# One more gathered tile per round of eight blocks fetched row by row in a message-passing layer

**Profiler page.** The page is one execution under the profiler, slowest core; times in us unless marked ns, Lnnn a source line. Parts: engine busy times, 40 slices in busy tenths (PEclk is TensorE's granted clock), DMA queues, the critical chain, the costliest instruction groups (busy, mean ns, idle before and its releaser), DMA issues.

```text
span 3883.7 us, 55690 instructions
## 1 busy us (share of the span) xinstructions
PE 2404.5 (62%) x10672; PEld 2073.2 (53%) x10672; DVE 1730.4 (45%) x1976; ACT 134.2 (3%) x248; POOL 2916.1 (75%) x3047
## 2 busy tenths in 40 slices
PE   6575656666655666666666666666666666665655
PEld 4475545555544555555555555555555555555544
DVE  6565544443443444443344344344344444455444
ACT  6300000000000000000000000000000000000000
POOL 7777767777777777777777777777777777777776
PEclk9787777766678776766677776767776677778777
DMA  8233332222222222222222222222222222333322
GB/s 226 92 81 94 88 82 79 81 85 79 79 86 79 79 87 79 79 87 79 79 82 84 79 79 87 79 79 87 79 79 87 80 79 90 94 115 109 113 82 68
DMA packets 174185, 342.75 MB, mean 88 GB/s; under 512 B 83543, under 2 KB 95623, under 8 KB 173515
## 3 DMA queue, kind: packets, MB, share of 16 engines
q0 software_dynamic: 97248, 199.36, 18.4%
q1 hardware_dynamic: 57877, 125.02, 10.1%
q10 hardware_dynamic: 18774, 15.81, 1.6%
HBM read 327.11 MB, written 12.81 MB: 88 GB/s over the span
## 4 chain that ended last, share of the span: by engine, by line
POOL 44%; issue 22%; PE 15%; DMA 7%; SPq 6%; DVE 4%; ACT 1%; ACTq 0%; POOLq 0%; DVEq 0%
POOL rows L462 22%; POOL x_all L462 22%; PE pre L545 8%; PE seg L598 4%; SPq L349 4%; DMA rows<-table,index 3%; DMA x_all<-table,index 2%; DVE rows L1033 1%; DVE x_all L1033 1%; SPq L345 1%; DMA attrs<-in_attr 1%; PE spare L643 1%; ACT rows L814 1%; PE pre L566 1%; PE spare L613 1%
## 5 line engine op out<-in xcount | busy, mean ns | idle before, releaser
L545 PE MATMUL pre<-w_attr_sb,attrs 128*128 128x256 f32 x3126 | 1309.6, 590 | 1353.2 <-DVE rows L1033 642.5
L462 POOL DMA_INDIRECT x_all<-table,index x1493 | 1430.7, 958 | 455.5 <-issue 444.8
L462 POOL DMA_INDIRECT rows<-table,index x1474 | 1416.2, 961 | 470.5 <-issue 434.3
L545 PEld LDWEIGHTS pre<-w_attr_sb,attrs 128*128 128x128 f32 x3126 | 882.5, 297 | 1580.3 <-DVE rows L1033 654.5
L1033 DVE TENSOR_TENSOR x_all<-pre,x_all 128x1024 f32<-128x1024 f32 x192 | 234.9, 1223 | 956.2 <-DMA x_all<-table,index 766.7
L1033 DVE TENSOR_TENSOR rows<-pre,rows 128x1024 f32<-128x1024 f32 (+1 forms) x190 | 232.0, 1221 | 927.8 <-DMA rows<-table,index 808.3
L598 PEld LDWEIGHTS seg<-space,rows 128*128 128x128 f32 x3178 | 470.9, 226 | 27.6 <-DVE rows L1152 4.9
L598 PEld LDWEIGHTS seg<-space,x_all 128*128 128x128 f32 x3072 | 468.8, 231 | 23.4
L598 PE MATMUL seg<-space,rows 128*128 128x80 f32 x3178 | 448.6, 303 | 5.1 <-DVE rows L1152 4.5
L598 PE MATMUL seg<-space,x_all 128*128 128x80 f32 x3072 | 444.0, 308 | 0.0
L1087 DVE TENSOR_REDUCE h_space<-space 128x240 f32<-128x1920 f32 x130 | 438.1, 3370 | 0.0
(11 more groups left out here) (83 smaller groups left out, 540.5 us busy)
## 6 DMA issues: line engine op xcount, KB each, us to landing
attrs<-in_attr SPq DMA_DIRECT2D x130, 768.0 KB
x_all<-table SPq DMA_DIRECT2D x3008, 0.5 KB
rows<-table SPq DMA_DIRECT2D x2816, 0.5 KB
rows<-table ACTq DMA_DIRECT2D x2688, 0.5 KB
x_all<-table ACTq DMA_DIRECT2D x2496, 0.5 KB
x_all<-table,index POOLq DMA_INDIRECT x1493, 2.5
rows<-table,index POOLq DMA_INDIRECT x1474
table<-rows SPq DMA_DIRECT2D x25, 224.0 KB
```

The costliest lines, as they stand in the source:

```text
L462: pool.indirect_dma_start(slot_rows(j)[:, t, :], None, source, bass.IndirectOffsetOnAxis(index[0:EDGES, j, t:t + 1], 0))\
L545: return pe.matmul(columns(j, q, PAIR)[:, two * 2 * D:(two + 1) * 2 * D], attrs[:, j % 2, start:start + EDGES], w_attr_sb[:, :], start=Tru ...
```

**Old kernel.**

- time, median of 3: 3878.33 us (3877.43 to 3883.27)
- profiled execution: 3885.44 us, span 3883.7 us
- POOL (GpSimd) busy: 2916.1 us, 75%
- PE (TensorE) busy: 2404.5 us, 62%
- DVE (VectorE) busy: 1730.4 us, 45%
- ACT (ScalarE) busy: 134.2 us, 3%
- chain that ended last: POOL 44%, issue 22%, PE 15%, DMA 7%, SPq 6%, DVE 4%
- DMA: 342.75 MB, mean 88 GB/s

**Reference program.**

```python
h = jnp.maximum(_layernorm(x, axis=-1), 0.0)
row, col = src, dst
m_in = jnp.concatenate([h[row], edge_attr], axis=1)
m = jax.nn.relu(m_in @ msg_w1 + msg_b1)
messages = m @ msg_w2 + msg_b2
aggregated = jax.ops.segment_sum(messages, col, num_segments=x.shape[0])
u_in = jnp.concatenate([h, aggregated], axis=1)
u = jax.nn.relu(u_in @ upd_w1 + upd_b1)
return x + u @ upd_w2 + upd_b2
```

**Change tried.** Slot 0 joins the slots whose last tile is fetched row by row. This holds for blocks 8, 16, and so on up to 112; blocks 120 and 128 belong to the last rounds, with `SINGLE_LATE` as before. The fetches of a round are spread over its eight steps, so their places move as well: 28 sets of 16 rows per engine and round instead of 24.

```diff
-SINGLE = (5, 6, 7, 1, 2, 3)
+SINGLE = (5, 6, 7, 0, 1, 2, 3)
 SINGLE_LATE = (5, 7, 2)
```

**Estimate beforehand.** The prediction took GpSimd's back-to-back gathers to bound the edge-block stage: 3878.3 - 17.6 us for 14 gathers + 2.5 us for longer gathers = 3863.2 us. It predicted 3863 us, range 3857 to 3872.

**Outcome.** The edit cost 0.94% of the run time.

The changed kernel took 3915.81 us (median of 6, 3911.96 to 3917.85) against 3878.9 us of the kernel before (median of 6): ratio 1.0094, interval 1.0081 to 1.0107. It is 37 us slower. The profiled executions are 30 us apart (spans 3913.7 and 3883.7 us); most of the rest is that the execution profiled before, at 3885.44 us, was 6.5 us above the median of its kernel.

What follows compares the result with a forecast made beforehand.

Steps and rivals of the forecast that it cites:

- GpSimd sets the time and issues its gathers back to back, one per 1.26 us; VectorE and TensorE have room.: Edge-block stage: gathers of 0.96 us plus 0.30 us gap bound the time; VectorE waits 501 us of 1000 for rows.
- 14 gathers of 1.26 us are taken away, 17.6 us.: Blocks 8, 16, ... 112: one gather fewer in each, every one worth one spacing of GpSimd, 17.6 us saved.
- 64 fetches take SyncE 24.7 us and fit in its block of 29 us: SyncE's queue, seven slots: with 2 us around them the fetches fit, so attribute loads aren't held up.
- the pause of 9.8 us ahead of an attribute load: SyncE's queue before the change: 18.5 us of a 30.9 us block go to 48 fetches, then it waits 9.8 us.
- The strongest way to a loss: Steps of 64 fetches: SyncE exceeds 29 us, 14 rounds each lose over 1.3 us, about 3880 us; within 0.2% had 0.12.
- Gathers get longer by 0.001 us each while more rows are fetched, which gives back 2.5 us.: All 2,590 gathers: an estimated 0.001 us more on each would be 2.6 us, taken as 2.5 us lost.
- equal mean gathers of 0.955 us: Middle (six fetched tiles a round) against 3500 to 3700 us (three): same gather time, read as no dependence on the fetches.

**Why the prediction was wrong.**

The kernel was forecast to gain about 15 us and lost 37. The main cause is one stall near the start, and it comes from SyncE's queue. At the start GpSimd is some blocks ahead of the engines behind it. Until block 15 these work off the backlog, at 22.7 us a block before the change, where a block later takes 29.5 us (2827 us for blocks 16 to 111). How fast they can is set by SyncE: one load of edge attributes, then 48 row fetches, then the next load. With seven slots there are 56 fetches a block on average, and the attribute loads of blocks 3 to 15 come 25.6 us apart in place of 22.7. TensorE waits 123 us for attributes between 300 and 550 us, where it waited 85. At block 16 GpSimd may no longer be more than three chunks ahead of the segment sums (the limit in `LEAD` holds only from there on) and stands still for 36.4 us, then for 9.0 us; before, its longest such wait was 6.1 us. All its waits of this kind together grew by 34.5 us, and the first gather of block 16 starts 30.3 us late. Behind that point nothing more is lost, and nothing gained: blocks 16 to 111 take 2827 us in both kernels. Three measurements show it (ratios are to the kernel before):

- With slot 0 fetched row by row only in the first two of its fourteen rounds the kernel was 34 us slower than a control, the kernel with six slots whose loops are written out in the same way; with it fetched so only in the other twelve, 2 us slower.
- With SyncE's share of slot 0's rows in the first two rounds, 2 x 64 rows, issued by ScalarE the attribute loads were back at 22.7 us and the ratio fell from 1.0094 to 1.0018.
- With GpSimd allowed six chunks ahead in place of three, SyncE was just as late, but GpSimd's longest wait fell from 36.4 to 15.9 us, and the ratio fell to 1.0018 as well: most of the lateness costs time through that limit. The kernel before was not run with the wider limit.

Point by point:

- *GpSimd sets the time and issues its gathers back to back, one per 1.26 us; VectorE and TensorE have room.* Right from about 600 us on: GpSimd's waits for a segment matmul between 1500 and 2500 us are 7.0 us in all, none over 0.3 us. That TensorE waits for VectorE stands in none of the rows given for it, but the trace of the kernel before has it, with 377 us in that stretch. But this was read from the middle and the late part of the run alone. The stage from 250 to 550 us, in which SyncE's queue sets the time, was never looked at, though the kernel before already shows it: TensorE waits 84.7 us there for attributes, and VectorE and GpSimd wait for it in turn.
- *14 gathers of 1.26 us are taken away, 17.6 us.* The gathers are gone, and each was worth what was said: in the accounting of the two profiles they and their gaps come to 17.6 us. The gain is real, but it was used up by the last term below.
- *64 fetches take SyncE 24.7 us and fit in its block of 29 us, so the attribute load isn't held up and the transferred work is off the path.* This is the step that failed. It holds in the middle of the run: between 1500 and 2500 us TensorE has no wait for attributes in the changed kernel. While the engines catch up a block took only 22.7 us on average; the pause of 9.8 us ahead of an attribute load that was to pay for 16 more fetches doesn't exist there, and a series of 64 took 26.3 us against 19.1 us for 48. The strongest way to a loss was named rightly as SyncE falling behind, at about 3880 us, but was thought of as a small loss in each of 14 rounds. It is one large loss, in the first two.
- *Gathers get longer by 0.001 us each while more rows are fetched, which gives back 2.5 us.* The mechanism was right in kind and the term mis-sized by a factor of five or more. Between 800 and 3300 us the mean gather went from 0.957 to 0.964 us, and between 3450 and 3850 us, where both kernels fetch the same tiles row by row, it is 0.954 us in both. Over the whole kernel the busy time of the gathers shows 12.6 us of growth. By measured times, fetching slot 0's rows in twelve rounds to no use, with no gather saved, cost 15.4 us (10 to 24 by the interval), and twelve gathers are worth 12 x 1.26 = 15.1 us. So even without the stall the change would have brought nothing, and the kernel with slot 0 fetched row by row in the last twelve rounds only, 2 us slower than its control, shows it. The estimate took equal mean gathers of 0.955 us, in the middle with six fetched tiles a round and between 3500 and 3700 us with three, as a sign of a small price. But the two stretches differ in more than that: the DMA engines were busy 0.28 of the time in the one, and 0.38 and 0.34 in the two halves of the other. Such a comparison doesn't isolate the fetches. Why a gather takes longer while rows are fetched isn't settled by these runs.

The Trainium skill, in "Perfetto Trace Analysis", section "What 'DMA-bound' means", lists the issuing sequencer beside the DMA engines as what a kernel may be bound by. The trace agrees for this stage: SyncE's row fetches and the loads of their offsets are 59% and 16% of the chain of waits between 300 and 530 us, while the DMA engines are busy 0.33 of that time. The same page, section "DMA Optimizations", advises to balance DMAs over the engines that can issue them where issuing is the limit; moving 128 rows from SyncE to ScalarE in the first two rounds gave back 0.76%.

What stays open: the kernel whose early rows ScalarE issues is still 6 us over the kernel before, with GpSimd waiting 18.7 us in place of 12.4 us at the start (waits over 2 us each). Its six more microseconds of waiting fit that, but so do the written-out loops, which took 2 us by themselves, within the noise, and no run took them apart.

**What to carry to other kernels.**

Work moved to a queue with room in the steady stage must also fit the stage in which the pipeline catches up, because there, as here with 22.7 us in place of 29.5, the blocks can be shorter and the pause that was to pay for it isn't there: look at the queue's timeline in every stage, the first above all, for loads that follow the work before them without a pause. A load that others wait for should not stand behind a long series of small fetches on one queue. And a unit of work taken off the bottleneck engine is worth its spacing less what the moved work adds to all that remain: measure that by issuing the moved work without saving anything.

**What the runs showed of the hardware.**

- A row fetched with its own DMA, 512 bytes from an offset in a register, holds SyncE's queue for 19.08 / 48 = 0.40 us in the catching-up stage and for 18.53 / 48 = 0.386 us in the middle; loads of 16 offsets, some 1.15 us each, fall into that time. For 128 rows that is about 50 us of queue time, against 1.26 us of GpSimd for an indirect gather of as many rows.
- Such fetches from two other queues cost GpSimd time though they leave its queue alone: 12 more sets of 128 rows, with no gather saved, cost 15.4 us, about 1.3 us for each set, which is just the price of one gather. In the traces before and after the change the mean gather grew from 0.957 to 0.964 us where one more tile a round was fetched so, and stayed at 0.954 us where none was.
